# Loading and transposing the square weights of a GNN stage: two issuing engines, the first half in four pieces, column and edge work moved behind the products

### What is the reference?

```python
x = x + gnn(layernorm(x), edges)       # x is 96 x 1024, float32
x = x + moe(layernorm(x))              # 8 experts, FF = 2736, all computed densely
x = x + gcn(layernorm(x))              # one 1024 x 1024 linear, then adjacency
x = x + int8_linear(layernorm(x))

def gnn(x, edges):                     # wq ... wo: seven matrices, 1024 x 1024
    q, k, v = x @ wq.T + bq, x @ wk.T + bk, x @ wv.T + bv
    q2 = (q @ wiq.T + biq) ; k2 = (k @ wik.T + bik) ; v2 = (v @ wiv.T + biv)   # 16 heads of 64
    scores = q2 @ k2.T / 8 + mask(edges)      # the mask comes from 3072 edges
    return softmax(scores) @ v2 @ wo.T + bo
```

### What was edited?

The quadrants 0 and 1 of every half are issued by SyncE and the quadrants 2 and 3 by ScalarE, the latter for half i + 4 behind the evacuation of product i. Halves of wiq, wik, wiv and gcn_w take one transfer per quadrant in place of four. Half 0 has a semaphore for each of its four pieces; VectorE transposes each piece when it has come, and TensorE starts each quarter of product 0 on it. The small loads move from ScalarE's start to SyncE, behind its share of half 1. On TensorE the columns and the edge transposes come behind product 0, and the side work shifts: parts 0 to 2 behind products 1 to 3, parts 3 and 4 behind product 4, 5 and 6 behind products 5 and 6, 7 and 8 behind product 8. On VectorE `edge_rows` comes behind transpose 0, and `edge_codes` with side part 0 behind transpose 4; transposes 10 and 11 come ahead of side part 7.

```diff
@@ -318,11 +324,34 @@
             return 2 * LOAD_ORDER.index(m) + hf
 
         def half_loads(i):
-            return 1 if LOAD_ORDER[i // 2] == LO else Q * (HALF // B // PIECE)
+            if i == 0:
+                return 0
+            m = LOAD_ORDER[i // 2]
+            return 1 if m == LO else Q * PIECES if m in QUADRANT_OUT else Q
 
         def half_loaded(i):
 
             return 16 * sum(half_loads(j) for j in range(i % HSLOTS, i + 1, HSLOTS))
+        def wait_transposed(eng, i):
+            if i == 0:
+                eng.wait_ge(s_first, PIECES)
+            else:
+                eng.wait_ge(s_wt, i)
+        def quadrant_pieces(i, q):
+            m, hf = LOAD_ORDER[i // 2], i % 2
+            dst = ring[B * q:B * (q + 1), i % HSLOTS, :]
+            if m in QUADRANT_OUT:
+                w = SQUARES[m].rearrange("(r g b) (q i) -> q b g r i", r=Q, b=B, q=Q)
+                dst = dst.rearrange("p (g r i) -> p g r i", r=Q, i=QF)
+                return [(dst[:, g, :, :], w[q, :, hf * PIECES + g, :, :]) for g in range(PIECES)]
+            w = SQUARES[m].rearrange("(h o b) (q i) -> h q b o i", h=2, b=B, q=Q)
+            return [(dst.rearrange("p (o i) -> p o i", i=QF), w[hf, q, :, :, :])]
 
         def wait_taken(eng, name):
 
@@ -411,13 +440,39 @@
 
                 m, hf = LOAD_ORDER[i // 2], i % 2
                 if m != LO:
-                    sp.wait_ge(s_wt, i + 1)
+                    wait_transposed(sp, i)
                 else:
                     sp.wait_ge(s_t, TINDEX[(("w", m, hf), KD - 1)] + 1)
 
+            def small_loads():
+                for k, (v, t) in enumerate(((src_in, 0), (dst_in, 1), (etype_in, 2))):
+                    sp.dma_start(e_int[:, t, :], v.rearrange("(c j) -> c j", j=P)).then_inc(s_edges, 16)
+                sp.wait_ge(s_rows0, 2)
+                for i, v in enumerate(VECTORS):
+                    rows = vec_rows[i * KD:(i + 1) * KD, :]
+                    if i in QUADRANT_OUT:
+                        sp.dma_start(rows.rearrange("k (q b) -> k q b", b=B), v.rearrange("(q k b) -> k q b", q=Q, b=B)
+                                     ).then_inc(s_rows, 16)
+                    else:
+                        sp.dma_start(rows, v.rearrange("(k j) -> k j", j=P)).then_inc(s_rows, 16)
...
+                sp.dma_start(b2_sb, b2).then_inc(s_small, 16)
             sp.dma_start(x[:, :], x_in).then_inc(s_x, 16)
-            for i in range(HALVES):
+            for g in range(PIECES):
+                for q in LOW_QUADRANTS:
+                    dst, src = quadrant_pieces(0, q)[g]
+                    sp.dma_start(dst, src).then_inc(s_piece[g], 16)
+            for i in range(1, HALVES):
                 m, hf, s = LOAD_ORDER[i // 2], i % 2, i % HSLOTS
+                if i == 2:
+                    small_loads()
                 if i >= HSLOTS:
                     half_freed(i - HSLOTS)
                 if i == 8:
@@ -429,17 +484,9 @@
                                  SQUARES[m][hf * HALF:(hf + 1) * HALF, :].rearrange("(c p) i -> p c i", p=P)
                                  ).then_inc(s_full[s], 16)
                     continue
-
-                if m in QUADRANT_OUT:
-                    w = SQUARES[m].rearrange("(r g b) (q i) -> q b g r i", r=Q, b=B, q=Q)
-                else:
-                    w = SQUARES[m].rearrange("(g r b) (q i) -> q b g r i", r=PIECE, b=B, q=Q)
-                dst = ring[:, s, :].rearrange("p (g r i) -> p g r i", r=PIECE, i=QF)
-                ng = HALF // (B * PIECE)
-                for g in range(ng):
-                    for q in (0, 2, 1, 3):
-                        sp.dma_start(dst[B * q:B * (q + 1), g, :, :], w[q, :, hf * ng + g, :, :]
-                                     ).then_inc(s_full[s], 16)
+                for q in LOW_QUADRANTS:
+                    for dst, src in quadrant_pieces(i, q):
+                        sp.dma_start(dst, src).then_inc(s_full[s], 16)
 
             def load_up_like(e, g, slot, src):
                 c0, w = GROUPS[g][0] * P, group_width(g)
@@ -571,29 +618,23 @@
                     if taken(TINDEX[name])[0] == "a":
                         take(name, weights(m)[:, k, hf * HALF:(hf + 1) * HALF], tbank[TINDEX[name] % TB][:, :])
 
-            def small_loads():
-                for k, (v, t) in enumerate(((src_in, 0), (dst_in, 1), (etype_in, 2))):
-                    nc.scalar.dma_start(e_int[:, t, :], v.rearrange("(c j) -> c j", j=P)).then_inc(s_edges, 16)
...
-            small_loads()
+            def load_high(i):
+                if i >= HSLOTS:
+                    wait_transposed(act, i - HSLOTS)
+                for q in HIGH_QUADRANTS:
+                    for dst, src in quadrant_pieces(i, q):
+                        nc.scalar.dma_start(dst, src).then_inc(s_full[i % HSLOTS], 16)
+            for g in range(PIECES):
+                for q in HIGH_QUADRANTS:
+                    dst, src = quadrant_pieces(0, q)[g]
+                    nc.scalar.dma_start(dst, src).then_inc(s_piece[g], 16)
+            load_high(1)
             deviation(0)
             take(("x0", 1), aT[:, HC:KD, :], tbank[1][:, 0:HC * N].rearrange("p (k n) -> p k n", n=N))
+            load_high(2)
+            load_high(3)
 
             def take_product(m, hf):
 
@@ -612,9 +653,11 @@
             wait_taken(act, ("cols", 0))
             for m in range(LIV):
                 take_product(m, 0)
+                load_high(2 * m + HSLOTS)
                 if m == 0:
                     take(("edges", 0), eT, tbank[3][:, 0:4 * EC].rearrange("p (a c) -> p a c", c=EC))
                 take_product(m, 1)
+                load_high(2 * m + HSLOTS + 1)
                 if m == 1:
 
                     act.wait_ge(s_spv, 1)
@@ -880,6 +923,14 @@
 
                 m, hf = LOAD_ORDER[i // 2], i % 2
                 s = i % HSLOTS
+                if i == 0:
+                    for g in range(PIECES):
+                        dve.wait_ge(s_piece[g], 16 * Q)
+                        w = PIECE * D
+                        src = ring[:, s, g * w // Q:(g + 1) * w // Q].rearrange("p (o k a) -> p k o a", k=KD, a=B)
+                        dst = weights(m)[:, :, g * P:(g + 1) * P].rearrange("p k (o b) -> p k o b", b=B)
+                        nc.vector.transpose(dst, src).then_inc(s_first, 1)
+                    return
                 dve.wait_ge(s_full[s], half_loaded(i))
                 if i >= 4:
                     dve.wait_ge(s_o, 2 * (i // 2 - 2) + 2)
@@ -910,18 +961,27 @@
                 link(nc.vector.tensor_tensor(code[:, 0, :], code[:, 0, :], code_base, ALU.add))
 
 
-            for i in range(4):
+            transpose_weights(0)
+            edge_rows()
+            for i in range(1, 4):
                 transpose_weights(i)
-                if i == 1:
-                    edge_rows()
+            transpose_weights(4)
             edge_codes()
-            for i in range(4, 2 * LIV):
-                side_work(i - 4)
-                transpose_weights(i)
-            side_work(2 * LIV - 4)
-            transpose_weights(2 * LIV)
+            side_work(0)
+            transpose_weights(5)
+            side_work(1)
+            transpose_weights(6)
+            side_work(2)
+            transpose_weights(7)
+            side_work(3)
+            side_work(4)
+            transpose_weights(8)
+            side_work(5)
+            transpose_weights(9)
+            side_work(6)
+            transpose_weights(10)
+            transpose_weights(11)
             side_work(7)
-            transpose_weights(2 * LIV + 1)
             side_work(8)
             softmax_a()
             dve.wait_ge(s_bo, 16)
@@ -1160,6 +1220,8 @@
                 w = weights(m)
                 for c in range(HC):
                     col = hf * HALF + c * P
+                    if m == 0 and hf == 0:
+                        pe.wait_ge(s_first, c + 1)
                     for k in range(KD):
                         last = nc.tensor.matmul(b[:, c * N:(c + 1) * N], w[:, k, col:col + P],
                                                 src[:, k, :], start=(k == 0), stop=(k == KD - 1))
@@ -1176,16 +1238,25 @@
             pe.wait_ge(s_const, 1)
             pe.wait_ge(s_ln, 1)
             transpose_rows("x0", ln)
-            pe.wait_ge(s_rows, ROW_LOADS)
-            b = open_bank(("cols", 0))
-            nc.tensor.transpose(b[:, 0:C_BG], vec_rows, ident[0:C_BG, 0:C_BG])
-            for first, rows in ((C_BG, bg_rows), (C_B1, b1_rows)):
-                for e in range(NE):
-                    nc.tensor.transpose(b[:, first + e * FC:first + (e + 1) * FC], rows[:, e, :], ident[0:FC, 0:FC])
-            for k in range(KD):
-                last = nc.tensor.transpose(b[:, C_CEN + k * NE:C_CEN + (k + 1) * NE], cen[:, k * P:(k + 1) * P],
-                                           ident[0:NE, 0:NE])
-            last.then_inc(s_t, 1)
+            def columns():
+                pe.wait_ge(s_rows, ROW_LOADS)
```

(61 more changed lines are left out.)

### What did one profiled run look like?

One profiled execution on the slowest core, in us unless ns is written; L12 is line 12 of the kernel. 1 busy time (PEld: TensorE's weight loads), 2 busy tenths in 40 slices (PEclk: granted clock), 3 DMA queues, 4 the chain that ended last, 5 costly groups with the idle time before them and its releaser, 6 DMA issues.

```text
span 1007.2 us, 13501 instructions
## 1 busy us (share of the span) xinstructions
PE 940.7 (93%) x4858; PEld 704.4 (70%) x4858; DVE 857.9 (85%) x777; ACT 646.5 (64%) x707; POOL 141.6 (14%) x103
## 2 busy tenths in 40 slices
PE   3799997999999999999999999999999999999985
PEld 3799853677767766776677767767776677677652
DVE  3777755589989998999989988989998989998974
ACT  0011154577787768777877787778777877787640
POOL 1720000001400140014002200410140014001400
PEclk9889998799999999999999999999999999999977
DMA  9999983499999999999998999899989999999600
GB/s 226 260 263 278 299 293 115 150 311 335 330 361 352 343 334 366 370 320 335 386 375 305 362 384 373 297 364 370 369 298 367 370 337 311 372 377 347 234 1 16
DMA packets 165533, 308.56 MB, mean 306 GB/s; under 512 B 6595, under 2 KB 76659, under 8 KB 165508
## 3 DMA queue, kind: packets, MB, share of 16 engines
q1 hardware_dynamic: 164706, 307.92, 90.4%
q10 hardware_dynamic: 802, 0.30, 0.2%
HBM read 307.80 MB, written 0.39 MB: 306 GB/s over the span
## 4 chain that ended last, share of the span: by engine, by line
PE 38%; DVE 26%; DMA 16%; issue 11%; ACT 6%; SPq 3%; DVEq 0%; ACTq 0%
PE bank L1294 24%; DVE w_lo L949 21%; DMA ring<-in_L_ffn_W_dram 9%; PE bank L1164 6%; DMA ring<-in_L_ffn_Wg_dram 6%; ACT w_hi L647 5%; SPq L441 3%; PE bank L1171 3%; DVE hid L1010 1%; DVE arena L1028 1%; PE bank L1330 1%; DMA ring<-in_L_gnn_wiq_dram 1%; DVE h_lo L1023 1%; PE bank L1430 1%; PE bank L1198 1%
## 5 line engine op out<-in xcount | busy, mean ns | idle before, releaser
L949 DVE TENSOR_TENSOR w_lo<-ring,w_hi 128x2048 fp32r<-128x2048 f32 (+3 forms) x288 | 612.8, 2161 | 55.3 <-ACT w_hi L647 54.6
L647 ACT CAST w_hi<-ring 128x2048 fp32r<-128x2048 f32 (+3 forms) x288 | 496.9, 1742 | 128.6 <-DMA ring<-in_L_ffn_Wg_dram 59.8
L1294 PE MATMUL bank<-w_hi,x_hi 128*96 128x512 f32 (+2 forms) x784 | 293.6, 374 | 8.5 <-DVE w_lo L949 7.0
L1294 PE MATMUL bank<-w_lo,x_hi 128*96 128x512 f32 (+2 forms) x784 | 291.8, 372 | 0.0
L1294 PE MATMUL bank<-w_hi,x_lo 128*96 128x512 f32 (+2 forms) x784 | 291.2, 371 | 0.0
L1294 PEld LDWEIGHTS bank<-w_hi,x_hi 128*96 128x96 f32 x784 | 127.5, 163 | 56.5 <-DVE w_lo L949 10.9
L1294 PEld LDWEIGHTS bank<-w_hi,x_lo 128*96 128x96 f32 x784 | 127.8, 163 | 39.9
L1294 PEld LDWEIGHTS bank<-w_lo,x_hi 128*96 128x96 f32 x784 | 127.6, 163 | 39.5
L1294 PE MATMUL bank<-w_hi,h_hi 128*96 128x512 f32 (+1 forms) x352 | 142.3, 404 | 11.6 <-DVE w_lo L949 10.8
L1294 PE MATMUL bank<-w_lo,h_hi 128*96 128x512 f32 (+1 forms) x352 | 138.6, 394 | 0.0
L1294 PE MATMUL bank<-w_hi,h_lo 128*96 128x512 f32 (+1 forms) x352 | 138.0, 392 | 0.0
(11 more groups left out here) (182 smaller groups left out, 683.5 us busy)
## 6 DMA issues: line engine op xcount, KB each, us to landing
ring<-in_L_ffn_W_dram SPq DMA_DIRECT2D x64, 2048.0 KB, 9.4
ring<-in_L_ffn_Wg_dram SPq DMA_DIRECT2D x32, 2048.0 KB, 9.3
ring<-in_L_ffn_W_dram SPq DMA_DIRECT2D x16, 1536.0 KB, 8.3
ring<-in_L_ffn_Wg_dram SPq DMA_DIRECT2D x8, 1536.0 KB, 9.1
ring<-in_L_ffn_Wg_dram SPq DMA_DIRECT2D x8, 1216.0 KB, 7.3
ring<-in_L_ffn_W_dram SPq DMA_DIRECT2D x8, 1216.0 KB, 6.4
ring<-in_L_ffn_W_dram SPq DMA_DIRECT2D x8, 1024.0 KB, 7.0
ring<-in_L_gnn_wq_dram SPq DMA_DIRECT2D x32, 128.0 KB, 6.0
```

The costliest lines, as they stand in the source:

```text
L647: nc.scalar.copy(hi, raw).then_inc(s_hi, 1)
L949: nc.vector.tensor_tensor(lo, raw, hi.bitcast(F32), ALU.subtract).then_inc(s_lo, 1)
L1294: last = nc.tensor.matmul(b, x_parts[xp], w_parts[wp], start=(start and i == 0), stop=(stop and i == 2))
```

### How fast was the old version?

| what | value |
|---|---|
| time, median of 3 runs | 1010.97 us (1010.53 to 1014.19) |
| the profiled execution's own time | 1008.76 us |
| its span | 1007.2 us |
| TensorE busy | 940.7 us (93%) |
| VectorE busy | 857.9 us (85%) |
| ScalarE busy | 646.5 us (64%) |
| GpSimd busy | 141.6 us (14%) |
| read from HBM | 307.80 MB, 306 GB/s over the span |

### What happened to the run time?

New time over old: 1.0105, so slower.

The changed kernel takes 1021.23 us (median of 4 runs, 1020.52 to 1021.58), against 1010.75 us for the kernel before on the same chip (1006.27 to 1014.19): ratio 1.0105, 95% interval 1.0065 to 1.0146. It is about 1% slower. The profiled execution took 1020.52 us with a span of 1018.8 us, 11.6 us longer than before.

A forecast was written before the change was run, and what follows sets the result against it. The prediction took TensorE in the first 120 us to be held by weights, then by order; an earlier start bringing product 5 from 81.45 to near 77 gained about 4.5 to 5.5 us, giving 1005.6 us, range 1000.5 to 1010.5.

The forecast's parts named there:

- Product 0 on pieces at about 14 us, product 1 at about 29: TensorE's start: product 0 starts near 14 us, not 20.66, ending near 24; half 1 is turned near 29, not 32.81.
- The second keys near 52 us, product 3 near 56: Keys after product 2 wait for transpose 4, its data landing 2 to 4 us earlier; keys start near 52, product 3 near 56.
- Product 5 near 77 us: Adding product 3 and keys (11), product 4 (7.4), moved edges (2.6): product 5 starts near 77, against 81.45; 4.5 to 5.5 gained.
- Two issuing engines are worth at most 5% more rate: Weight loads: a second issuing engine helps little, at most 5% more rate, as DMA share already stood at 1.13 with 255 GB/s.
- The strongest way to the other side, 1012 us: Late small loads, ScalarE's loads after evacuations and scores waiting for transpose 11 eat the gain: 1012 us; slower by over 0.5%: 0.06.
- The expert stage passes the shift on: The expert stage starts earlier by the same amount as product 5, about 4.5 to 5.5 us.

### Why was the prediction wrong?

The main cause of the slowdown is that the upper quadrants of the weights (2 and 3, ScalarE's share) land too late, and that VectorE's edge and score work stands behind their transposes. TensorE waits 11.43 us ahead of product 5 and 9.36 us ahead of product 9, and the granted clock after each wait is 0.50, the lower of its two levels. With the loads put back as they were and everything else kept, the two waits shrank to 1.2 and 1.0 us, and the first matmul of the expert stage started at 177.35 us in place of 192.80 (176.25 in the kernel before).

Step by step:

- **Product 0 on pieces at about 14 us, product 1 at about 29: right.** They started at 14.62 and 29.37.
- **The second keys near 52 us, product 3 near 56: right in kind, too careful.** They were at 49.56 and 52.84, since half 4 was transposed from 42.98 in place of 48.84. At the start of product 4 the kernel was 7.4 us ahead: 73.89 less 64.37, less 2.1 for the count of edges that had moved behind it.
- **Product 5 near 77 us: this step failed.** It started at 85.89. The sum went on with bare products and took the data of half 7 for granted, because before the loads had run ahead of the products by then: VectorE transposed half 7 at 76.72 without waiting for it. In the changed kernel ScalarE issued its share of half 7 at 62.52 us, behind the evacuation of product 3; the half could be transposed at 80.70, 18 us later, and TensorE's next step stood behind that transpose. By 60 us the loads as a whole were ahead (16.91 MB against 14.80 MB); only the share that was needed next was not.
- **Two issuing engines are worth at most 5% more rate: wrong in both directions.** A DMA share of 1.13 was read as a full machine, but the share was 1.11 at 342 GB/s and 1.14 at 198. With both queues at work, one on quadrants 0 and 1 and one on 2 and 3, the rate reached 342 GB/s, against 255 to 270 before (20 to 90 us). With SyncE's queue alone it was 194 to 208 GB/s. Since ScalarE's share waits for evacuations and SyncE's does not, SyncE ran ahead into later halves, alone and slowly, and the share that was needed came last.
- **The strongest way to the other side, 1012 us: right in part, priced too low.** It named ScalarE's loads behind evacuations and scores behind transpose 11, but not the adjacency step behind transpose 7, nor the clock; the small loads, which it also named, cost TensorE no wait. The whole loss up to the expert stage is 16.55 us (192.80 less 176.25). From the start of product 4 to the first product of wiv the changed kernel needed 78.14 us (142.51 less 64.37) and the kernel before 52.07, with 2.1 of the difference for the moved count. The two waits are 20.8 us of the remaining 23.9; the slower products 5 and 9 are 2.8 and 1.9; product 8, at the full clock this time, gives 1.7 back. 23.9 less the 7.4 that the kernel was ahead is the 16.5.
- **The expert stage passes the shift on: nearly.** The shift of 16.55 us at its start is 11.6 us in the span. From that first matmul to the end of the span, where the code is the same, the profile before took 831.0 us and the profile of the changed kernel 826.0; with the loads put back it was 836.1. Whole executions of one and the same kernel differ by 12.5 us (1001.15 to 1013.70 us in 19 runs of the kernel before), so the remaining 5 us are not attributed, and the start of the expert stage is the better measure of what an edit did.

How the parts of the late landing weigh against each other:

- With ScalarE's second issue moved one evacuation forward, the expert stage of the profiled execution started at 183.32 us, and 9.5 of the 16.55 us came back. So the moment of the issue accounts for about half. The time, 1016.15 us with a ratio of 1.0095 to the kernel before, does not tell it from the changed kernel's 1.0105.
- With SyncE issuing all quadrants from half 2 on, one after another, no gate was left and the kernel took 1024.69 us: at 213 to 222 GB/s a half of 2 MB takes almost 10 us, and VectorE waited 3.2 to 5.6 us for each of the halves 2, 3 and 4. With the same engine alternating the quadrants 0, 2, 1, 3 in small pieces it was 266 to 271 GB/s. So what is written at the same time counts as much as when it is issued.
- Small pieces within one half of the partitions did not help (208 GB/s with SyncE's queue alone; the kernel took 1024.94 us). Pairing quadrant 0 with 1 and 2 with 3 across the two queues lowered the rate with both at work to 299 GB/s at 11 to 15 us, where the changed kernel had 342, and to 242 at 39 to 45 us; that kernel took 1027.72 us.

Most of these rates fit together if the partitions 0 to 63 and 64 to 127 have separate ways in, each worth about 200 GB/s for these packets. The Trainium skill, "SBUF — State Buffer", section "Door 1: The DMA port swizzle", says so: a partition's bit 6 chooses the port of a pair, and 32 or 64 partitions within one half reach only eight of the sixteen ports. The traces here agree in the main: 194 to 222 GB/s with one half written at a time, up to 342 with both. It is an inference from the rates, and one stretch does not fit it plainly: from 70 to 84 us in the changed kernel both queues moved packets, one into each half, and the rate was 218 GB/s.

The Trainium skill, "DMA: Bandwidth & Descriptors", section "Issuing engines are not separate DMA queues", says that issuing on several engines only saves the time of issuing. Here the second queue, on the other half of the partitions, raised the rate to 342 GB/s at a DMA share of 1.11, against 255 to 270 GB/s at 1.11 to 1.13 in the kernel before (20 to 90 us), so in this case the measurement goes further than that sentence.

With VectorE's order put back at two places (the adjacency step ahead of transpose 7, the score work ahead of transpose 11) and the new loads kept, the kernel took 1012.85 us, and the expert stage started at 180.23. The waits of 11.43 and 9.36 us went, and the lateness came out at gcn_w, with 6.14 us. Taking either the loads or the order away gives back 12.6 to 15.4 of the 16.55 us: order and loads act together.

Left open: with the loads put back the expert stage starts only 1.1 us later than before, but the time is 0.58% longer than before (0.24% to 0.92%), or 4.9 us between the medians. Its profile shows a granted clock of 0.98 at 300 to 400 and at 600 to 700 us, where the profile of the kernel before has 1.00, but one profile of each is no proof. Why the rate was 218 GB/s from 70 to 84 us with both queues moving is open. What holds ScalarE's transfers still for about 6 us after their issue while SyncE's queue is full (issued at 62.52 and 63.21, one packet moved up to 68) was seen and not explained. A kernel with both the old order and the earlier issue wasn't tried, nor one in which both queues wait for the same event.

### What carries over to other kernels?

When a load is split between two issuing engines, look at which partitions each queue fills while the other is silent: a queue that stays within partitions 0 to 63 ran at about 200 GB/s, both halves together at up to 342. Here the ungated share ran ahead and the gated one, which the consumer waited for, came last; gating both by the same event is what this suggests, though no run here tried it. Before moving work of an in-order engine behind a wait, find out which other engine waits for that work, and when the data of that wait will land under the new issue times, not the old ones.

### What did the runs show of the hardware that was not expected?

- The DMA share stood between 1.11 and 1.14 at 194, 216, 242, 266 and 342 GB/s. It did not tell a slow pattern of writes from a fast one.
- For 1 KB packets: 194 to 208 GB/s with one queue in one half of the partitions, 213 to 222 with one queue filling one quadrant after another in the order 0, 2, 1, 3, 266 to 271 with one queue alternating 128 KB pieces in that order, 245 with one queue alternating the quadrants 0 and 2, up to 342 with two queues, one in each half (but 218 in one stretch of 14 us), 242 to 299 with two queues that start in the same half.
- Transfers of 512 KB that ScalarE issued at 62.52 and 63.21 us had moved one packet by 68 us, with SyncE's queue busy at 194 GB/s; the half was ready at 80.70.
